# Routed experts: rows fetched by a token list and added by index to a total, instead of scattered, stored and gathered

**Profiler page.** How to read it: one execution, slowest core, us unless ns; L and a number is a source line. 1 busy time by engine, 2 the same in 40 slices (tenths; PEclk the granted TensorE clock), 3 DMA queues, 4 the chain that set the end, 5 groups by cost and what they waited for, 6 DMA issues and landing times. The chain is left out here.

```text
span 1190.1 us, 20177 instructions
## 1 busy us (share of the span) xinstructions
PE 1034.9 (87%) x5668; PEld 841.1 (71%) x5669; DVE 938.5 (79%) x1916; ACT 770.8 (65%) x1450; POOL 247.5 (21%) x291
## 2 busy tenths in 40 slices
PE   3779999999999999999999999999996885999910
PEld 2668877778787877778777877877885653777710
DVE  7579978888797888888798888878886484888833
ACT  1458878787787878778787877878874332444400
POOL 3120112002111200211020021102002364112155
PEclk9899999999999999999999999999998687999965
DMA  9990010010001001000100010010002982233234
GB/s 152 150 333 12 1 42 22 1 36 22 6 0 36 27 1 33 22 8 0 36 27 1 20 29 14 0 36 9 1 1 58 259 291 90 88 101 101 84 112 122
DMA packets 51022, 70.84 MB, mean 60 GB/s; under 512 B 11856, under 2 KB 41232, under 8 KB 50704
## 3 DMA queue, kind: packets, MB, share of 16 engines
q1 hardware_dynamic: 43472, 51.33, 15.2%
q0 software_dynamic: 7488, 18.88, 7.3%
HBM read 51.32 MB, written 23.07 MB: 63 GB/s over the span
## 5 line engine op out<-in xcount | busy, mean ns | idle before, releaser
L635 DVE TENSOR_TENSOR pl<-pt,ph 128x512 fp32r<-128x512 f32 x512 | 333.3, 684 | 61.0 <-ACT ph L536 59.6
L624 DVE CUSTOM_DVE_ANT_0 pr<-slot,mask 128x1024 f32<-128x1024 f32 x256 | 309.4, 1217 | 42.3 <-issue 27.2
L536 ACT ACTIVATE ph<-pt 128x512 fp32r<-128x512 f32 x512 | 292.9, 598 | 70.6 <-PE pt L481 55.8
L481 PE MATMUL pt<-ident,pr 128*128 128x128 f32 x2048 | 300.3, 274 | 27.4 <-DVE pl L635 19.7
L531 ACT ACTIVATE pr<-pr,nbias 128x1024 f32<-128x1024 f32 x256 | 294.1, 1149 | 37.5 <-DVE nbias L629 37.3
L481 PEld LDWEIGHTS pt<-ident,pr 128*128 128x128 f32 x2048 | 249.3, 141 | 89.7 <-DVE pl L635 23.8
L415 PE MATMUL po<-ph,v 128*128 128x512 f32 x512 | 236.7, 462 | 2.3 <-PE slot L397 2.0
L465 PE MATMUL slot<-kh,q 128*128 128x512 f32 x512 | 204.9, 400 | 20.0 <-DVE mx L624 13.5
L368 POOL TENSOR_TENSOR xacc<-xacc,y 128x512 f32<-128x512 f32 x64 | 82.8, 1294 | 620.8 <-ACT y L549 620.8
L466 PE MATMUL slot<-kl,q 128*128 128x512 f32 x512 | 201.7, 394 | 0.0
L416 PE MATMUL po<-pl,v 128*128 128x512 f32 x512 | 201.4, 393 | 0.0
(11 more groups left out here) (156 smaller groups left out, 1178.2 us busy)
## 6 DMA issues: line engine op xcount, KB each, us to landing
expert_rows<-y SPq DMA_DIRECT2D x1, 6144.0 KB, 36.9
w<-in_L_ffn_expert_w_dram SPq DMA_DIRECT2D x16, 384.0 KB, 10.3
xin<-expert_rows SPq DMA_DIRECT2D x48, 128.0 KB, 2.1
expert_results<-yo POOLq DMA_DIRECT2D x48, 128.0 KB, 2.0
mask<-in_adj_dram POOLq DMA_DIRECT2D x4, 1024.0 KB, 28.3
kh<-kh SPq DMA_DIRECT2D x16, 256.0 KB, 3.4
kl<-kl SPq DMA_DIRECT2D x16, 256.0 KB, 3.1
v_all<-pr SPq DMA_DIRECT2D x4, 1024.0 KB, 10.4
```

What stands on the lines that cost most here:

```text
L481: last = pe.transpose(pts[kt % WAYS][:, t * P:(t + 1) * P], pr[:, m % 2 * TC + t, kt * P:(kt + 1) * P], ident[:, :])
L536: act.activation(ph[:, kt % RING, :], pts[kt % WAYS][:, :], ACT.Copy).then_inc(s_ph, 1)
L624: dve.tensor_tensor_reduce(pr[:, i, cols], slots[k % 2][:, :], mask[:, qt, cols], 1.0, -3.0e38, ALU.add, ALU.max, mx[:, i, half:half + 1]) ...
L635: dve.tensor_tensor(pl[:, kt % RING, :], pts[kt % WAYS][:, :], f32(ph[:, kt % RING, :]), ALU.subtract).then_inc(s_pl, 1)
```

**Timings so far.**

| what | us |
|---|---|
| time, median of 3 runs (1188.78 to 1190.01) | 1189.46 |
| span of the profiled execution | 1190.1 |
| TensorE matmul busy in it | 1034.9 |
| VectorE busy in it | 938.5 |
| GpSimd busy in it | 247.5 |

**Computes.**

```python
h = xf @ shared_w1 + shared_b1
t = swiglu5(h, shared_act[0], shared_act[1], shared_act[2], shared_act[3], shared_act[4])
z = t @ shared_w2 + shared_b2
gate_probs = jax.nn.softmax(xf @ gate_w + gate_b, -1)
w, idx = jax.lax.top_k(gate_probs, K)                     # K = 2
w = w / jnp.sum(w, axis=-1, keepdims=True)
cw = jnp.sum(jax.nn.one_hot(idx, E, dtype=xf.dtype) * w[..., None], axis=1)
he = jnp.einsum('nd,edh->enh', xf, expert_w1) + expert_b1[:, None, :]
te = swiglu5(he, ...)                                     # clips, sigmoid, product; 384 -> 192
oe = jnp.einsum('enh,ehd->end', te, expert_w2) + expert_b2[:, None, :]
y = jnp.einsum('ne,end->nd', cw, oe)
return (y + z).reshape(shape)                             # the caller adds it to x
```

**Modification.** The rows are written once to memory in token order, each with two more elements: the weight of its first choice and the difference to the second. The slots are turned into a list, for each slot the token (plus 2,048 for a second choice), by 32 matmuls of one-hot matrices over the shared tiles' turns. From the list come two indices for each slot: take (the row to fetch) and give (the row of the total to add to; empty slots have rows of their own behind the 2,048). A routed tile is fetched by GpSimd with an indirect DMA, eight tiles ahead; GpSimd works out the weight of each of its rows; VectorE multiplies it into the activation and into the bias of the result. The shared result is stored to a total in memory, and each routed tile's rows are added to it by an indirect DMA that adds. Each such DMA waits for the one before. At the end one DMA copies the total to the output. The loop over routed tiles is unrolled on every engine. The zeroing of the row buffer is gone.

```diff
-            sp.wait_ge(s_zeros, 1)
-            sp.dma_start(rows.rearrange("(t p) d -> p t d", p=P),
-                         y[:, 0:1, :].broadcast_to([P, rows.shape[0] // P, D])).then_inc(s_rows_zero, 16)
...
+        XW = D + 2
+        RING = NT
+        CHUNK = 8
+        CHUNKS = TOPK * NT // CHUNK
+        LIST_TURNS = (3, 5)
+        LEAD = 8
+        total = nc.dram_tensor("expert_total", [N + P, D], F32, kind="Internal").ap()
...
-            for quad in range(LOOP // UNROLL):
-                body(quad)
-            with eng.Fori(LOOP // UNROLL, ALL // UNROLL) as quad:
+            for quad in range(ALL // UNROLL):
                 body(quad)
             body(ALL // UNROLL, DEPTH)
...
-            def load(quad, k):
-
-                i = (quad - NT // UNROLL) * UNROLL + k
-                sp.dma_start(xin[:, k, :], xs[bass.ds(i * P, P), :]).then_inc(s_xin[k], 16)
-
-
-
-            sp.wait_ge(s_scat, 16 * TOPK * NT)
-            sp.wait_ge(s_eid, 1)
-            sp.wait_ge(s_w, 16 * (2 + 2 * E))
-            for k in range(UNROLL):
-                load(NT // UNROLL, k)
-            with sp.Fori(NT // UNROLL + 1, ALL // UNROLL) as quad:
-                for k in range(UNROLL):
-                    sp.wait_ge(s_xt, quad * UNROLL + (k - UNROLL + 1))
-                    load(quad, k)
-            for t in range(NT):
-                sp.wait_ge(s_res, t + 1)
-                sp.dma_start(out[t * P:(t + 1) * P, :], xacc[:, t, :]).then_inc(s_out, 16)
-            sp.wait_ge(s_out, 16 * NT)
+            sp.wait_ge(s_first, 2)
+            for t in range(0, NT, 4):
+                sp.dma_start(xs[t * P:(t + 4) * P, :].rearrange("(t p) d -> p t d", p=P), xn[:, t:t + 4, :]).then_inc(s_rows, 16)
+            for t in range(0, NT, 4):
+                sp.wait_ge(s_yo, t + 4)
+                sp.dma_start(total[t * P:(t + 4) * P, :].rearrange("(t p) d -> p t d", p=P), xacc[:, t:t + 4, :]).then_inc(s_begun, 16)
+            sp.wait_ge(s_given, 16 * TILES)
+            sp.dma_start(out[:, :], total[0:N, :]).then_inc(s_out, 16)
+            sp.wait_ge(s_out, 16)
...
-            pool.wait_ge(s_place, 1)
+            pool.wait_ge(s_const, 9)
             for k in range(TOPK):
-                for t in range(NT):
-                    pool.indirect_dma_start(xs, bass.IndirectOffsetOnAxis(slot[:, k, t:t + 1], 0),
-                                            xn[:, t, :], None).then_inc(s_scat, 16)
-            with pool.Fori(NT // UNROLL, ALL // UNROLL) as quad:
+                pool.wait_ge(s_held, k + 1)
+                pool.tensor_tensor(held[:, k, :, :], f32(held[:, k, :, :]),
+                                   number[:, k, :].rearrange("p (t a) -> p t a", a=1).broadcast_to([P, NT, TILES]), ALU.mult).then_inc(s_named, 1)
+
+            def fetch(r):
+
+                pool.wait_ge(s_xt, r + 1)
+                pool.indirect_dma_start(xn[:, r % RING, :], None, xs,
+                                        bass.IndirectOffsetOnAxis(take[:, r:r + 1], 0)).then_inc(s_xin[r % RING], 16)
+
+            def weigh(r, expert):
+
+                b = r % UNROLL
+                row = xn[:, r % RING, :]
+                pool.wait_ge(s_xin[r % RING], 16 * (r // RING + 1))
+                if r >= UNROLL:
+                    pool.wait_ge(s_yo, NT + r - UNROLL + 1)
+                pool.tensor_scalar(share[:, b:b + 1], second[:, r:r + 1], row[:, D + 1:D + 2], row[:, D:D + 1],
+                                   ALU.mult, ALU.add).then_inc(s_share, 1)
+                pool.wait_ge(s_share, r + 1)
+                pool.tensor_tensor(scale[:, b:b + 1], share[:, b:b + 1], acts[:, bass.ds(expert, 1), 1], ALU.mult).then_inc(s_scale, 1)
+
+            pool.wait_ge(s_rows, 16 * NT // 4)
+            pool.wait_ge(s_listed, 3)
+            for r in range(LEAD):
+                fetch(r)
+            pool.wait_ge(s_eid, 1)
+            for quad in range(TILES // UNROLL + 1):
+                experts = tile_experts(pool, NT // UNROLL + quad)
                 for k in range(UNROLL):
-                    pool.wait_ge(s_yo, quad * UNROLL + (k + 1))
-                    i = (quad - NT // UNROLL) * UNROLL + k
-                    pool.dma_start(ys[bass.ds(i * P, P), :], yo[:, k, :]).then_inc(s_ys[k], 16)
-            for b in range(UNROLL):
-                pool.wait_ge(s_ys[b], 16 * (TILES // UNROLL))
-            for t in range(NT):
-                b = t % GATHER
-                if t >= GATHER:
-                    pool.wait_ge(s_res, t - GATHER + 1)
-                for k in range(TOPK):
-                    pool.indirect_dma_start(yg[:, b, k, :], None, ys,
-                                            bass.IndirectOffsetOnAxis(slot[:, k, t:t + 1], 0)).then_inc(s_yg[b], 16)
+                    if quad < TILES // UNROLL:
+                        weigh(quad * UNROLL + k, experts[k])
+                    if quad * UNROLL + k + LEAD < TILES:
+                        fetch(quad * UNROLL + k + LEAD)
+                    r = (quad - 1) * UNROLL + k
+                    if r >= 0:
+                        pool.wait_ge(s_yo, NT + r + 1)
+                        if r == 0:
+                            pool.wait_ge(s_begun, 16 * NT // 4)
+                        if r > 0:
+                            pool.wait_ge(s_given, 16 * r)
+                        pool.indirect_dma_start(total, bass.IndirectOffsetOnAxis(give[:, r:r + 1], 0), yo[:, k, :], None,
+                                                compute_op=ALU.add).then_inc(s_given, 16)
...
+            def token_list(part):
+
+                for c in (2 * part, 2 * part + 1):
+                    pe.wait_ge(s_here, c + 1)
+                    pe.wait_ge(s_named, c * CHUNK // NT + 1)
+                    for m in range(CHUNK):
+                        g = c * CHUNK + m
+                        last = pe.matmul(ps_count[:, 0:TILES], here[:, c % 2, m, :], held[:, g // NT, g % NT, :],
+                                         start=(g == 0), stop=(g == TOPK * NT - 1))
+                    last.then_inc(s_list, 1)
...
+                    src = xn[:, i % RING, :]
+                    if not is_shared(i):
+                        pe.wait_ge(s_xin[i % RING], (i // RING) * 16)
...
+                link(dve.tensor_copy(slot[:, :, :], slotf[:, :, :]))
+                linked()
+                link(dve.tensor_scalar(rem[:, :, :], slot[:, :, :], P - 1, None, ALU.bitwise_and))
+                linked()
+                link(dve.tensor_copy(remf[:, :, :], rem[:, :, :]))
+                linked()
+                link(dve.tensor_tensor(base[:, :, :], slotf[:, :, :], remf[:, :, :], ALU.subtract))
+                dve.wait_ge(s_const, 9)
+                linked()
+                for k in range(TOPK):
+                    dve.tensor_tensor(held[:, k, :, :], base[:, k, :].rearrange("p (t a) -> p t a", a=1).broadcast_to([P, NT, TILES]),
+                                      iota_j[:, :].rearrange("p (a j) -> p a j", a=1).broadcast_to([P, NT, TILES]), ALU.is_equal).then_inc(s_held, 1)
+                for c in range(CHUNKS):
+                    if c >= 2:
+                        yield
+                        dve.wait_ge(s_list, c - 1)
+                    k, t = c * CHUNK // NT, c * CHUNK % NT
+                    dve.tensor_tensor(here[:, c % 2, :, :], remf[:, k, t:t + CHUNK].rearrange("p (t a) -> p t a", a=1).broadcast_to([P, CHUNK, P]),
+                                      iota_s[:, :].rearrange("p (a s) -> p a s", a=1).broadcast_to([P, CHUNK, P]), ALU.is_equal).then_inc(s_here, 1)
...
+                dve.wait_ge(s_list, CHUNKS)
+                told = ps_count[:, 0:TILES]
+                dve.tensor_scalar(second[:, :], told, N + 0.5, None, ALU.is_gt).then_inc(s_listed, 1)
+                link(dve.tensor_scalar(spare[:, :], told, 0.5, trash[:, 0:1], ALU.is_lt, ALU.mult))
+                dve.wait_ge(s_listed, 1)
+                link(dve.scalar_tensor_tensor(known[:, :], second[:, :], -float(N), told, ALU.mult, ALU.add))
+                linked()
+                dve.tensor_scalar(take[:, :], known[:, :], 1.0, -1.0, ALU.max, ALU.add).then_inc(s_listed, 1)
+                dve.scalar_tensor_tensor(give[:, :], known[:, :], -1.0, spare[:, :], ALU.add, ALU.add).then_inc(s_listed, 1)
...
+            def first_rows():
+
+                dve.wait_ge(s_cw, 2)
+                dve.tensor_copy(xn[:, :, D], cw[:, 0, :]).then_inc(s_first, 1)
+                dve.tensor_tensor(xn[:, :, D + 1], cw[:, 1, :], cw[:, 0, :], ALU.subtract).then_inc(s_first, 1)
...
+                    if is_shared(j):
+                        factor = scalar_of(j, None, 1)
+                    else:
+                        factor = scale[:, j % UNROLL:j % UNROLL + 1]
+                        dve.wait_ge(s_scale, j - NT + 1)
...
-                        if not isinstance(l, int) or l >= NT + UNROLL:
-                            dve.wait_ge(s_ys[k], (quad - NT // UNROLL - 1) * 16)
```

(113 more changed lines are left out.)

**Forecast.** Old kernel bound by row traffic around the routed tiles, tensor and vector work within; now serial additions: 48 x 4.6 = 221 us from about 1010, ending near 1231, copy near 1245; 1240 us taken, range 1203 to 1285.

**After the run.** New time over old: 1.0464, so slower.

The kernel after takes 1244.9 us (median of 4 runs, 1243.68 to 1245.81) against 1189.74 us before (median of 4 runs; the 1189.46 above is that of 3): a ratio of 1.0464, 95% interval 1.0449 to 1.0479. It is slower by 55 us. The profiled executions differ by 51.8 us (1241.9 against 1190.1), and three stretches of them hold it.

A forecast was written before the change was run, and what follows sets the result against it.

The forecast's parts named there:

- GpSimd's own work: Routed tiles: two issues of 1.28 us and some 0.7 us for products, 3.3 us a tile; fetch and products fit inside the wait.
- Pace of the routed stage: Routed tiles: each addition waits for the one before, 4.6 instead of 2.6 us a tile, 221 us from about 1010.
- The tail: After the last result: 54 us of storing, gathering and adding go, 16 us for landing and copy come, a gain of 38.
- The list: Shared tiles: 5,632 more elements a partition in VectorE's wide compares, about 8 us, so shared tiles end that much later.
- The early 6 MB store: Store early in the kernel, removed by the change: not on the path, so no gain.
- The gap of 12.1 us: Idle TensorE before the first routed transpose: closes, so routed tiles start near 1000, a gain of 2 us.
- The way to the other side: Routed tiles: additions land sooner, GpSimd's work sets 3.3 us a tile, 1184 us; chance given for faster 0.10.

**Why the prediction was right, and which of its terms were not.**

The main cause of the 55 us: each addition to the total in memory waits until the one before has landed, and that sets the pace of the 48 routed tiles at 4.59 us where tensor and vector work took 2.6. The stretch from the first routed transpose to the last result grew by 84.7 us (135.4 to 220.0), and the shorter end, without store, gather and sum, gave back 27.4. With the wait loosened (two totals, so that an addition waits for the one before the last, and their sum left out) the kernel took 1209.04 us, 36 less. It stayed 19 us slower than before, because GpSimd's own work, 4.25 us a tile, is a second limit right below the first: only 13 of the 36 us come while GpSimd still fetches, 21 after. With the additions turned into plain scatters and two small products moved from GpSimd to VectorE the kernel took 1182.92 us; with that move alone, and the additions kept, 1246.24.

The steps of the prediction follow, one by one. The first is read off this line, the last scatter in GpSimd's timeline of the kernel before:

```profile
997.38 0.97 POOL L903 DMA_INDIRECT expert_rows<-xn,slot  x1 [0.30 <-issue]
```

- Pace of the routed stage. The prediction put one addition at 4.6 us and the stage at 221 us from about 1010. Measured are 4.59 us, the first addition issued at 1013.74 and the last at 1229.64. The sum was right; two of its parts were not, and they cancelled, which is luck. The prediction read the landing of a plain scatter as 3.71 us and added 0.9 for the reading of the target. But the chain of before lists 31 scatters as work of GpSimd and the 32nd, issued at 997.38, as a DMA piece, and that piece starts with the issue, not after it, as the line above shows. The last scatter was thus issued at 997.38, not 996.10, and landed 2.42 us later. (The description of the chain ahead of the prediction has the same slip.) What fills the difference is a landing that is longer by 1.3 us, 3.73 us for an addition at the chain's end, and 0.73 us from a landing to the next issue, which the prediction did not count: together 4.46. The 2.6 us that it set against this is the step from one transpose to the next; its quotient, 134.5 us by 48 tiles, is 2.8, as the stretch also fills and empties the pipeline.
- GpSimd's own work. The prediction put it at 3.3 us a tile and inside the wait, with 0.7 us for the two products, for which it named no row. It is 4.25 us, seen where the wait was loosened: the two products and the gaps around them take about 1.1 us, and the issue of an addition holds GpSimd 1.9 us to the next issue, not 1.28. It still fits, barely. Moving the products to VectorE therefore gained nothing alone (1246.24 us), and 41 us once the wait was loosened too (1168.41 against 1209.04).
- The tail. A gain of 38 us was forecast, counted from the last addition's issue with 16 us for landing and copy. Landing and copy took 12.3 us (1229.64 to 1241.9): the 2 MB copy took 8.3 us, where the rate of the 6 MB store had given 12.3. The prediction's terms add up to 1231 + 16 = 1247 us; it took 1240, with no term for the step down, and 1244.9 lies between.
- The list. It cost the shared tiles 10.5 us, not 8: from the first transpose behind the count matmuls to the 17th tile's turn they took 56.4 us after (939.9 to 996.33) and 45.9 before, worked out as 943.69 to 2.6 us past the 16th tile's transpose at 986.96. The wide compares kept VectorE busy for 9.1 us, and the 32 matmuls, for which the prediction had no term, TensorE for 5.9; how the 10.5 us divides between them is not shown. The gap of 12.1 us in front of the routed tiles closed, as forecast, and they start at 996.33 where about 1000 was expected.
- The early 6 MB store. The prediction saw no gain in its removal. The experts' first transpose came at 915.73 before and at 911.95 after, and between 910.89 and 914.87 in the four kernels tried on top of it. These five have the same attention stage and differ by 4 us, with one profile of each, so a gain from the removed store is not shown; the 3.8 us between the two profiles are part of the 5.5 us by which the routed tiles start earlier.

The way to the other side, 1184 us with additions that land sooner and GpSimd's own work as the limit, did not occur. Where GpSimd's work was the limit (two totals) the kernel took 1209.04 us, as that work is 4.25 us a tile and not 3.3. The kernel with plain scatters came to about the forecast time (1182.92 us) for another reason: there the products are on VectorE, and landing and turn, 2.43 + 0.74 us, set the pace.

The page "DMA: Bandwidth & Descriptors" of the Trainium skill, section "Rules for kernel authors", says that an accumulating DMA reads its destination and writes it later with nothing held in between, and that one should wait for the earlier DMA's semaphore. A longer landing, 3.8 against 2.4 us here, fits the first half; that an addition would be lost without the wait no run here shows. The same page, section "Anatomy of one DMA", fits a DMA issued by GpSimd as 2.0 us plus its bytes over 436,000 per us. For the 128 KB of a tile that is an estimate of 2.3 us: the plain scatter's 2.42 us agrees, the addition's 3.8 does not.

**What to carry to other kernels.**

Additions to one target in memory that wait for each other are a serial chain: the price of a step is the landing plus the turn to the next issue (here 3.8 + 0.7 us), and it has to be set against the pace of the loop it joins (here 2.6 us). Where the target can be split, so that neighbouring steps don't wait for each other, the price falls to the issuing engine's own work (here 4.25 us), so add that up as well: it is the next limit, and taking it away first gained nothing here (1246.24 against 1244.9 us). What it costs to add the split targets up comes on top, and was left out here. A period without idle time does not prove that an engine is the limit; the stretch where part of its work is missing does (here the last tiles, without fetches, kept 4.5 us). Nor does a releaser that a profile names prove a wait: check that it belongs to the same tile (here a result of VectorE was named that belonged three tiles further on).

**What the runs showed of the hardware.**

- An indirect DMA of 128 rows of 1 KB lands 2.43 us after the start of its issue at the chain's end when it overwrites (median of all 48: 2.5), and mostly 3.5 to 4.0 us after when it adds (median of all 48: 3.8).
- The adding form also holds GpSimd longer: from its start to that of a fetch behind it took 1.89 us (1101.32 to 1103.21), with two totals and the products on VectorE, against 1.3 (median) for the plain form in the kernel with plain scatters and 1.28 between plain scatters before.
- A product of one element a partition took GpSimd 0.92 us right behind the issue of an addition, where it starts before the profile ends that issue (1153.91 against 1152.84 + 1.60), and 0.34 to 0.50 us in the four cases where it stood behind a fetch.
